# The third part of queries and keys, the stack's write and the values' load moved in an attention and expert kernel

## The edit

`lo` moves from the end of one quarter to the quarter before it, in front of that quarter's scatters on GpSimd and of `vload` and `load`; `write` moves a quarter sooner; `vload` comes ahead of `load` in the quarter that both are in. Nothing else is touched.

```diff
-    late = ((("turn_qk", 20), ("lo", 16)), (("turn_o", -5), ("msplit", 7), ("write", 15)),
-            (("qk", 22), ("turn_y", -6)), (("load", 13), ("vload", 5), ("proj", -7), ("turn_m", 5)))
+    late = ((("turn_qk", 20), ("write", 16)), (("turn_o", -5), ("msplit", 7)),
+            (("qk", 22), ("turn_y", -6)), (("lo", 17), ("vload", 5), ("load", 13), ("proj", -7), ("turn_m", 5)))
```

## The program it belongs to

```
xn  = layernorm(x)                                     # x: 32 x 256 x 128, f32
q, k, v = heads(xn @ Wqkv.T)                           # 16 heads of 8
q, k = rope(q), rope(k)
s   = where(j <= i and i - j <= 64, q @ k.T / sqrt(8), -inf)
att = (softmax(s) @ v) @ Wproj.T + bproj
w, idx = top2(xn @ gate_w.T + gate_b); w = softmax(w)
ffn = sum over the two experts e of w_e * (gelu(xn @ w1[e] + b1[e]) @ w2[e] + b2[e])
out = x + att + ffn
```

## Where the time went without the edit

| | before |
|---|---|
| median of 3 runs | 727.33 us (725.55 to 729.07) |
| profiled execution, its own time | 722.43 us |
| its span | 720.1 us |
| mean granted TensorE clock | 0.969 |
| busy: PE, DVE, POOL, ACT | 646.4, 477.7, 385.1, 361.3 us |
| chain that ended last: PE, DVE, DMA, issue | 72%, 14%, 6%, 5% |
| DMA queue of SyncE (q1) | 142472 packets, 135.76 MB, 67.6% of 16 engines |

### One profiled run, no edit

How to read it: one execution, slowest core, us unless ns; L and a number is a source line. 1 busy time by engine, 2 the same in 40 slices (tenths; PEclk the granted TensorE clock), 3 DMA queues, 4 the chain that set the end, 5 groups by cost and what they waited for, 6 DMA issues and landing times.

```text
span 720.1 us, 26522 instructions
## 1 busy us (share of the span) xinstructions
PE 646.4 (90%) x10234; PEld 522.4 (73%) x10238; DVE 477.7 (66%) x1353; ACT 361.3 (50%) x681; POOL 385.1 (53%) x483
## 2 busy tenths in 40 slices
PE   5667999878797999899899899999999999999876
PEld 2545677655565766667667799999999999997654
DVE  7858797898587788879886344444444444445765
ACT  1335777544465556556566344444444444445543
POOL 1763352348576777777641454545545455544354
PEclk9789999998999999999999999999999999999997
DMA  9578978676889887777788877777777777783988
GB/s 266 148 201 205 230 204 207 175 184 170 231 223 242 222 231 202 216 201 205 196 207 255 247 228 226 231 240 234 231 223 230 234 238 225 225 252 110 290 273 262
DMA packets 157355, 158.77 MB, mean 220 GB/s; under 512 B 20336, under 2 KB 132104, under 8 KB 157232
## 3 DMA queue, kind: packets, MB, share of 16 engines
q1 hardware_dynamic: 142472, 135.76, 67.6%
q0 software_dynamic: 8640, 17.97, 7.4%
q10 hardware_dynamic: 6120, 3.36, 1.8%
HBM read 102.59 MB, written 59.06 MB: 224 GB/s over the span
## 4 chain that ended last, share of the span: by engine, by line
PE 72%; DVE 14%; DMA 6%; issue 5%; SPq 1%; POOL 1%; ACT 1%; ACTq 0%; DVEq 0%; POOLq 0%
PE ps L736 17%; PE ps L723 17%; PE ps L672 8%; DVE mx L918 6%; PE ps L607 5%; PE ps L614 3%; PE ps L580 3%; PE ps L656 3%; PE ps L649 3%; PE ps L700 2%; PE ps L591 2%; PE ps L710 2%; PE ps L645 2%; PE ps L685 2%; DMA maxima<-mT 1%
## 5 line engine op out<-in xcount | busy, mean ns | idle before, releaser
L1221 POOL DMA_INDIRECT chosen_y<-xn,to x142 | 136.0, 958 | 138.9 <-DVE xn L984 114.9
L918 DVE TENSOR_REDUCE mx<-ps 128x8 f32<-128x1024 f32 x128 | 156.4, 1222 | 63.6 <-PE ps L614 63.3
L1116 ACT ACTIVATE hb<-ps,xn 128x256 f32<-128x256 f32 x284 | 116.7, 471 | 148.2 <-PE ps L723 148.1
L1095 ACT ACTIVATE PT<-ps 128x1024 f32<-128x1024 f32 x128 | 131.1, 1024 | 92.0 <-PE ps L656 86.2
L1215 POOL DMA_INDIRECT slots_x<-xn,pos x128 | 125.5, 981 | 54.7 <-issue 32.8
L736 PEld LDWEIGHTS ps<-xn,hb 128*128 128x128 f32 x1136 | 137.8, 192 | 3.6
L736 PE MATMUL ps<-xn,hb 128*128 128x128 f32 x1136 | 138.1, 275 | 0.0
L723 PE MATMUL ps<-xn 128*128 128x256 f32 x568 | 134.4, 379 | 0.0
L723 PEld LDWEIGHTS ps<-xn 128*128 128x128 f32 x568 | 102.4, 190 | 11.0
L672 PE MATMUL ps<-PT,V 128*32 128x64 f32 (+1 forms) x3072 | 86.1, 244 | 5.3 <-issue 4.0
L978 DVE TENSOR_TENSOR xn<-ps,xn 128x256 f32<-128x256 f32 x71 | 30.1, 424 | 84.6 <-PE ps L736 84.5
(11 more groups left out here) (132 smaller groups left out, 886.8 us busy)
## 6 DMA issues: line engine op xcount, KB each, us to landing
xn<-experts SPq DMA_DIRECT2D x71, 578.0 KB, 4.1
QK<-stack SPq DMA_DIRECT2D x128, 192.0 KB
stack<-sp SPq DMA_DIRECT2D x64, 192.0 KB
xn<-slots_x SPq DMA_DIRECT2D x71, 132.0 KB
stack<-sp SPq DMA_DIRECT2D x64, 128.0 KB
xn<-chosen_y SPq DMA_DIRECT2D x32, 256.0 KB, 5.4
stack<-sp SPq DMA_DIRECT2D x64, 64.0 KB
Vc<-values SPq DMA_DIRECT2D x32, 128.0 KB
```

What stands on the lines that cost most here:

```text
L918: e.tensor_reduce(mo[:, :, :, c, t], ps[:, 0:2, :].rearrange("p g (h k) -> p g h k", k=P), AX.X, ALU.max, negate=True).then_inc(v_mx, 1)
L1095: e.activation(PT[:, u % 2, :], ps[:, stb(u):stb(u) + 2, :].rearrange("p c k -> p (c k)"), ACT.Exp, scale=SCALE).then_inc(a_exp, 1)
L1116: e.activation(hb[:, s, c, :], ps[:, 2 * s + c // 2, (c % 2) * SL:(c % 2 + 1) * SL], ACT.Gelu, bias=b1b[:, i % NW, c:c + 1]).then_inc(a_ge ...
L1221: e.indirect_dma_start(out=Ys, out_offset=bass.IndirectOffsetOnAxis(ap=to[:, i % 4, j:j + 1], axis=0), in_=yb[:, i % 4, j, :], in_offset=N ...
```

## On the chip

Change in run time: -1.3%.

The changed kernel takes 718.92 us, the median of ten runs (712.55 to 723.96); the kernel before, timed beside it, 729.51 us in ten (721.56 to 734.98). The ratio is 0.9868 with a 95% interval of 0.9816 to 0.9921, some 9.6 us. The ratios leave out executions over 1.5% above the fastest of their kernel, so that they are not quite the quotients of the medians, which lie 10.6 us apart here. The two profiled executions lie nearer to each other, 720.52 against 722.43 us, because that of before took 7 us less than the median of its kernel.

A forecast was written before the change was run, and what follows sets the result against it. The tensor engine was taken to bound the attention stage, idling mostly before scores matmuls. 727.3 us less 6 us of stack-load idles gave 721.3; predicted 721.5 us, 8 times in 10 between 715 and 728 us.

The forecast's parts named there:

- Many of the idles before L607 are stack loads that landed late: Attention stage, TensorE before scores matmuls: 32.3 us in 70 idles, 18 us beyond 0.2 us each, a third taken as stack loads.
- The write must land before the load can start, 1.66 us a block, and most of it should go: SyncE at the stack's load: 19.9 us in 12 blocks waiting for the write's landing; most of 1.66 us each should go.
- The write is issued a quarter sooner, which gives a quarter more of lead: Stack's write on SyncE: issued a quarter sooner as GpSimd's subtraction leaves two scatters; the load lands about as much earlier.
- The values' load is worth nothing, since TensorE doesn't wait for ScalarE: Values' load ahead of the stack's load: takes most of ScalarE's 13.0 us idle, counted as nothing for the time.
- The sum, 6 us: Attention stage: a third of 18 us of idles, nearly all won; nothing on the expert stage; 727.3 less 6 is 721.3 us.
- the 18 us: TensorE's idles before scores matmuls, load side: what is left of 32.3 us with 0.2 us off each of 70.
- "The strongest way to the other side": Earlier write delays maxima transfers; exponentials slip 0.3 us in 32 blocks, 9.6 us, making 731 us; slower given 0.11.

## Review

### Why the prediction was right, and where it wasn't

**The outcome.** The change made the kernel 1.3% faster (ratio 0.9868, 0.9816 to 0.9921; medians 718.92 against 729.51 us). Its main cause is that the stack of queries and keys, which goes through DRAM between two layouts, is written and read back sooner. This is won in two places. In the later blocks SyncE hardly stands any more before the stack's load for the write to land (19.9 us in 12 waits became 4.0 us in 3, 200 to 360 us), and TensorE's idles before the scores that open a block, 5.1 us in five of the 13 blocks from 200 to 345 us, are gone there; with the first block's subtraction left at its old place that part alone measured 0.9944 (0.9911 to 0.9977), 4.1 us. And at the start the first block's subtraction no longer stands behind 14 normalization instructions on GpSimd, so that the third unit of scores began 4.6 us sooner (53.96 to 49.36 us); moving that one instruction alone measured 0.9960, 2.9 us, with an interval that reaches 1.0003. The two make 7.0 of the 9.6 us; the rest lies within the intervals and isn't placed.

**"Many of the idles before L607 are stack loads that landed late": right.** The profile of the kernel before puts them down to "issue", time without a releaser. In the kernel with only the values' load moved the chain of waits names each link: a scatter that waits for scores, the subtraction behind it, the write, 3.90 us to its landing, the load, 5.29 us to its landing, and then the scores.

**"The write must land before the load can start, 1.66 us a block, and most of it should go": right.** The load's distance from the moment its buffer comes free fell from 1.52 to 0.42 us on the mean of 13 blocks. The step that isn't shown is that such a wait is always worth time: with some scatters only tied to other units of scores SyncE's wait for the landing fell too (32.3 to 21.4 us, 20 to 420 us) and the time didn't (1.0023, 0.9992 to 1.0053), though that trace is the only one, of an execution of 732.56 us where the kernel's median is 727.35. The Trainium skill, "DMA: Bandwidth & Descriptors", section "Two DMAs through the same engine are not ordered", says that an engine which issues a DMA that reads what an earlier one writes has to wait for the earlier one's completion semaphore first. That wait is the one measured here, 19.9 us in 12 blocks before the change. What the schedule can do is let it pass while the engine waits for something else anyway, and here the buffer's wait does that.

**"The write is issued a quarter sooner, which gives a quarter more of lead": wrong.** Moved alone the write made 1.0012 (0.9976 to 1.0049) of the time, with the first scores at 50.4 us for 47.8, and put back to its old quarter within the whole change it left the full win, 0.9828. SyncE runs through its own list ahead of the quarters and only stops at semaphores. From block 15 to block 28 nothing lies between the write's two places in that list, so its program there is the same. The lead came from the subtraction, which is what the write waits for.

**"The values' load is worth nothing, since TensorE doesn't wait for ScalarE": wrong in its conclusion.** With the subtraction alone moved the kernel took 0.9925 of the time, with the values' load moved too and the write left 0.9828 (0.9868 in the whole change), so the values' load is worth several us. The reason given fits: when it was moved a whole block's time sooner, but still behind the stack's load, ScalarE's waits for values vanished and the ratio was 0.9954, no better than without it. What the prediction overlooked is SyncE, which carries the write, the load and the values' load one after the other. With the subtraction alone moved the write no longer waits for the subtraction (4.2 us, for 19.1 us before), but for SyncE, which stands for the stack's load and then issues two transfers of values (0.38 and 0.47 us). In front of the stack's load these are issued in time that SyncE spends waiting. That isn't all of it, however: moved alone, with the subtraction late, the values' load measured 0.9940 (0.9902 to 0.9978) as well, while the stack's load still went out 1.50 us after its buffer came free (the mean of 12 blocks) and the idles before the opening scores were still there. Where that is won remains open.

**The sum, 6 us: the start was left out of it.** For the 6 us of the later blocks 4.1 us was measured, in a kernel that lost 1.3 us at its start (third unit of scores at 55.24 us for 53.96), so the term was close. What the sum lacks is the start, 2.9 us by time or 4.6 us by the traces. The reading behind it was that the idles are of up to 2 us. But the totals it used gave the longest ones as 5.2 and 3.7 us: the first is the wait for the very first scores, 5.16 us on the weight-load side and 4.98 us on the matmul side, and the second is block 11's, 3.66 us at 186.96 us. So the start stood among the 18 us, of which a third was taken without looking where each idle lay. The wait for the first scores costs twice: TensorE's granted clock was 0.84 and 0.82 in the two windows of 10 us around it (1.00 in both after), and the first two units ran at the lower level, 0.64 us for four matmuls that take 0.41 us. That the sum of 721.3 us came near 718.9 us is in part luck: it was taken from the 727.33 us of three runs, which ten runs made 729.51 us, and a gain of 6 us stood against 9.6 us measured.

**"The strongest way to the other side", longer waits for the maxima: it didn't come.** ScalarE's waits for them fell from 8.9 us in 7 to 5.7 us in 5. (They were 10.9 us in 8 with the first block's subtraction left at its old place, in a kernel that won all the same.) In the whole change's chain from 200 to 350 us the maxima's two transfers have 9.1%, though, and VectorE's reductions 13.4% (5.5% before). That they bind next, and that this is why 1.1 us less of delay in each load brings only 0.27 us a block, fits but wasn't tested.

### What to carry to other kernels

When data goes through DRAM and back, draw the ring: what frees the producer, the producer, the issue of the write, its landing, the issue of the read, its landing, the consumer. Then ask of each engine's queue in it what else stands in front, and move those pieces into the time when the queue waits anyway; an issue that waits for a semaphore isn't hastened by moving it up its own queue when nothing lies in between, and when something does, that is held up with it (the write moved alone took 1.0012 of the time). And look at the first round of a pipeline apart: there the same move took away an idle of 4.98 us, where the longest before a block's scores from 200 to 345 us was 1.93 us, and with it a stretch at a granted clock of 0.82 to 0.84.

### What the runs showed of the hardware

- After an idle of 4.98 us TensorE's matmuls of 64x512 took 0.64 us for four, and 0.41 us from the third unit on, 6 us later; where the idle was 0.30 us, or 1.25 us in the kernel with only block 0's subtraction moved, they took 0.41 us at once. By the granted clock these are its levels of 1.2 and 2.4 GHz.
- On GpSimd a scatter of 128 rows to DRAM takes the engine 0.96 us and 0.30 us more until the next, 1.26 us each back to back, without a wait for anything that the profile shows.
- One kernel's times lie up to 1.9% apart (721.56 to 734.98 us in ten of the kernel before), more than each of these moves brings (0.4 to 0.8%): the two profiles alone would have given the change 2 us instead of 10.
